# A two-layer decoder in FP32: the last feed-forward in three BF16 parts, its weights loaded earlier, and the order of work in the dense cross-attention

## The edit

In the sparse self-attention the load of the second context group is issued ahead of the loads of x. In the dense cross-attention the slots begin earlier, x and q are projected up to three slots earlier, the output is turned and projected later, the loads for later parts are issued one every two quads, and the values of quad n - 1 are weighed directly behind the scores by query of quad n + 5 and ahead of everything else of the slot. The weights of the last feed-forward are loaded during the relative cross-attention. In the last feed-forward x and the hidden layer are each split in three BF16 parts (the value rounded, the rest rounded, the rest of that), the signs are BF16, every product is made once for each part into the same PSUM bank, and each sequence's up product runs two sequences ahead of its down product. ScalarE makes the first part, GpSimd the second, VectorE the rests and the third.

```diff
@@ -741,11 +741,10 @@
                 sp.dma_start(to, source).then_inc(keyed_loaded[i // 2], 16)
                 if i == 1:
                     load_group(0)
+            load_group(1)
             for i in range(1, B // X_GROUP):
                 these = slice(i * X_GROUP, (i + 1) * X_GROUP)
                 sp.dma_start(x[:, these, :], a["x"][these].rearrange("b s e -> s b e")).then_inc(x_loaded[i], 16)
-                if i == 1:
-                    load_group(1)
             for to, source in prefetch:
                 sp.dma_start(to, source).then_inc(prefetched, 16)
             for n, (kind, g, i, j) in enumerate(units):
@@ -1196,7 +1195,7 @@
     NQ = 4
     QUADS = B * NQ
     LEAD = 5
-    FIRST, END = -10, QUADS + 6
+    FIRST, END = -13, QUADS + 8
     KC = CTX // 3
     NC = CTX // KC
     DV = D + 1
@@ -1254,21 +1253,22 @@
             b, i = n // NQ, n % NQ
             if is_quad(n + LEAD):
                 pairs += [("query", n + LEAD, 0), ("query", n + LEAD, 1)]
-            if i == 1 and is_batch(b - 1):
+            if i == 0 and is_batch(b + 3):
+                miscs += [("q", b + 3)]
+            if i == 1 and is_batch(b - 2):
+                miscs += [("out", b - 2)]
+            if i == 2 and is_batch(b - 1):
                 miscs += [("back", b - 1)]
-            if i == 2 and is_batch(b - 1):
-                miscs += [("oT", b - 1)]
             if i == 2 and is_batch(b + 3):
                 pairs += [("k", b + 3, 0)]
-                miscs += [("x", b + 3)]
             if i == 3 and is_batch(b + 1):
                 miscs += [("max", b + 1)]
-            if i == 3 and is_batch(b + 3):
-                miscs += [("q", b + 3)]
+            if i == 3 and is_batch(b - 1):
+                miscs += [("oT", b - 1)]
+            if i == 3 and is_batch(b + 4):
+                miscs += [("x", b + 4)]
             if i == 3 and is_batch(b + 1):
                 pairs += [("v", b + 1, 0)]
-            if i == 3 and is_batch(b - 1):
-                miscs += [("out", b - 1)]
             if is_quad(n):
                 pairs += [("key", n, 0), ("key", n, 1)]
         pair_of, misc_of = {u: i for i, u in enumerate(pairs)}, {u: i for i, u in enumerate(miscs)}
@@ -1346,19 +1346,19 @@
                 load_context(b)
             for n in range(FIRST, QUADS):
                 b, i = n // NQ, n % NQ
-                if n == 2:
-                    for to, source in prefetch:
-                        sp.dma_start(to, source).then_inc(prefetched, 16)
+                if n >= NQ and n % 2 == 1 and n // 2 - NQ // 2 < len(prefetch):
+                    to, source = prefetch[n // 2 - NQ // 2]
+                    sp.dma_start(to, source).then_inc(prefetched, 16)
                 if i == 0 and is_batch(b + 2):
                     place_k(b + 2)
                 if i == 0 and is_batch(b + CONTEXTS) and b >= 0:
                     load_context(b + CONTEXTS)
                 if i == 2 and is_batch(b + 3):
                     swap_k(b + 3)
+                if i == 0 and is_batch(b + 3):
+                    swap_q(b + 3)
                 if i == 3 and is_batch(b + 1):
                     place_max(b + 1)
-                if i == 3 and is_batch(b + 3):
-                    swap_q(b + 3)
             sp.wait_ge(prefetched, 16 * len(prefetch))
 
         @block.tensor
@@ -1482,23 +1482,24 @@
                     turn_max(b + 1)
                 if is_quad(n + LEAD):
                     scores_by_query(n + LEAD)
-                if i == 1 and is_batch(b - 1):
+                if is_quad(n - 1):
+                    weigh_values(n - 1)
+                if i == 0 and is_batch(b + 3):
+                    project_q(b + 3)
+                if i == 1 and is_batch(b - 2):
+                    project_out(b - 2)
+                if i == 2 and is_batch(b - 1):
                     turn_back(b - 1)
-                if i == 2 and is_batch(b - 1):
-                    turn_output(b - 1)
                 if i == 2 and is_batch(b + 3):
                     project_k(b + 3)
-                    project_xT(b + 3)
-                if i == 3 and is_batch(b + 3):
-                    project_q(b + 3)
+                if i == 3 and is_batch(b - 1):
+                    turn_output(b - 1)
+                if i == 3 and is_batch(b + 4):
+                    project_xT(b + 4)
                 if i == 3 and is_batch(b + 1):
                     project_v(b + 1)
                 if is_quad(n):
                     scores_by_key(n)
-                if i == 3 and is_batch(b - 1):
-                    project_out(b - 1)
-                if is_quad(n - 1):
-                    weigh_values(n - 1)
 
         @block.scalar
         def _(act):
@@ -1535,6 +1536,8 @@
                 wait_pair(act, ("v", b, 0))
                 if b >= 2:
                     act.wait_ge(av_done, NQ * (b - 1))
+                else:
+                    act.wait_ge(ones_ready, 2)
                 source = banks(("v", b, 0))
                 nc.scalar.copy(v_one[:, b % 2, 0:2, :, 0:D], source[:KC, 0, :].rearrange("p (t h d) -> p t h d", t=2, h=H))
                 nc.scalar.copy(v_one[:, b % 2, 2, :, 0:D], source[:KC, 1, 0:E].rearrange("p (h d) -> p h d", h=H)).then_inc(
@@ -1565,18 +1568,18 @@
                     wait_misc(act, ("out", b - 1))
                 nc.scalar.copy(oT[:], ps_m[:, 0:EC * S].rearrange("p (c s) -> p c s", c=EC)).then_inc(misc_act, 1)
 
-            act.wait_ge(ones_ready, 2)
             for n in range(FIRST, END):
                 b, i = n // NQ, n % NQ
-                if i == 2 and is_batch(b - 1):
-                    take_oT(b - 1)
+                if i == 0 and is_batch(b + 3):
+                    take_q(b + 3)
                 if i == 2 and is_batch(b + 3):
                     take_k(b + 3)
-                    take_xT(b + 3)
                 if i == 3 and is_batch(b + 1):
                     take_max(b + 1)
-                if i == 3 and is_batch(b + 3):
-                    take_q(b + 3)
+                if i == 3 and is_batch(b - 1):
+                    take_oT(b - 1)
+                if i == 3 and is_batch(b + 4):
+                    take_xT(b + 4)
                 if i == 3 and is_batch(b + 1):
                     take_v(b + 1)
                 if is_quad(n):
@@ -1654,16 +1657,16 @@
                     row_max(n + LEAD, 1)
                     if (n + LEAD) % NQ == 3:
                         add_old((n + LEAD) // NQ)
-                if i == 0 and is_batch(b - 2):
+                if i == 1 and is_batch(b - 2):
+                    add_residual(b - 2)
+                if i == 2 and is_batch(b - 1):
+                    normalise(b - 1)
+                if i == 2 and is_batch(b + 3):
+                    turn_q(b + 3)
+                if i == 3 and is_batch(b - 2):
                     norm.apply(nc, dve, b - 2)
-                if i == 1 and is_batch(b - 1):
-                    normalise(b - 1)
-                if i == 0 and is_batch(b + 2):
-                    turn_q(b + 2)
                 if i == 3 and is_batch(b + 3):
                     turn_k(b + 3)
-                if i == 3 and is_batch(b - 1):
-                    add_residual(b - 1)
 
         @block.gpsimd
         def _(pool):
@@ -1683,12 +1686,12 @@
             nc.gpsimd.memset(v_one[:], 1.0).then_inc(ones_ready, 1)
             for n in range(FIRST, END):
                 b, i = n // NQ, n % NQ
-                if i == 0 and is_batch(b + 2):
-                    add_q(b + 2)
+                if i == 2 and is_batch(b + 3):
+                    add_q(b + 3)
                 if i == 3 and is_batch(b + 3):
                     add_k(b + 3)
-                if i == 3 and is_batch(b - 1):
-                    norm.gpsimd(nc, pool, b - 1, passed)
+                if i == 1 and is_batch(b - 2):
+                    norm.gpsimd(nc, pool, b - 2, passed)
...
@@ -2184,6 +2187,10 @@
                     fetch_rel(b + 1, quad - 2)
                 if n >= 1:
                     fetch_band(n - 1)
+                if n >= QUADS // 2 and n % 4 == 0 and (n - QUADS // 2) // 4 < len(prefetch):
+                    to, source = prefetch[(n - QUADS // 2) // 4]
+                    sp.dma_start(to, source).then_inc(prefetched, 16)
+            sp.wait_ge(prefetched, 16 * len(prefetch))
...
@@ -2528,206 +2535,292 @@
-def ffn_binary(nc, shared, name, a, out):
+def ffn_binary_weights(buf, a):
+
+    w = {"w1": buf.sb("w1", [P, EC, HID]), "bias1": buf.sb("bias1", [P, FC]), "w1_rows": buf.sb("w1_rows", [P, FC, E]),
+         "w2": buf.sb("w2", [P, FC, E]), "w2_rows": buf.sb("w2_rows", [P, EC, HID]), "bias2": buf.sb("bias2", [S, E])}
+    loads = [(w["w1"][:], a["L1_ffn_w1T"].rearrange("(c p) n -> p c n", p=P)),
+             (w["bias1"][:], a["L1_ffn_b1"]),
+             (w["w1_rows"][:], a["L1_ffn_w1"].rearrange("(c p) n -> p c n", p=P)),
+             (w["w2"][:], a["L1_ffn_w2T"].rearrange("(c p) n -> p c n", p=P)),
```

(244 more changed lines are left out.)

46 lines of the change are left out of this document (1 added, 45 removed).

## The program it belongs to

```python
# layer 0, cross-attention: 16 heads of 16, queries from x, keys and values from the context
Q, K, V = heads(x @ W_q.T), heads(ctx @ W_k.T), heads(ctx @ W_v.T)
Q, K = apply_rope(Q), apply_rope(K)
attn = softmax(einsum('bhqd,bhkd->bhqk', Q, K) / sqrt(16))
x = layernorm(x + merge(einsum('bhqk,bhkd->bhqd', attn, V)) @ W_o.T)
...
# layer 1, feed-forward: 256 -> 1024 -> 256, weights by sign and one mean size a row
binarize = lambda w: mean(abs(w), axis=1, keepdims=True) * sign(w)
h = gelu(x @ binarize(w1).T + b1)
x = layernorm(x + h @ binarize(w2).T + b2)
```

## Where the time went without the edit

| what | before |
|---|---|
| time, median of 3 | 1918.6 us (1914.16 to 1919.35) |
| profiled execution, its time and its span | 1915.82 us, 1914.0 us |
| busy over the span: PE, DVE, ACT, POOL | 1702.0, 1310.3, 1000.8, 762.4 us |
| 560 to 850 us (dense cross-attention), PE busy of 290 us | 257.34 us |
| 1805 to 1914 us (last feed-forward), PE, DVE, ACT, POOL busy of 109 us | 102.94, 29.41, 44.86, 26.18 us |
| load of l1ff_w, first piece of the chain that ended last | 1774.69 us, 5.42 us long |
| first scores by query, first and last scores by key (l0xa) | 533.3, 555.5, 870.5 us |

### Its profile

One profiled execution on the slowest core, in us unless ns is written; L12 is line 12 of the kernel. 1 busy time (PEld: TensorE's weight loads), 2 busy tenths in 40 slices (PEclk: granted clock), 3 DMA queues, 4 the chain that ended last, 5 costly groups with the idle time before them and its releaser, 6 DMA issues. The chain is left out here.

```text
span 1914.0 us, 48607 instructions
## 1 busy us (share of the span) xinstructions
PE 1702.0 (89%) x16548; PEld 1277.1 (67%) x16548; DVE 1310.3 (68%) x4860; ACT 1000.8 (52%) x3354; POOL 762.4 (40%) x1377
## 2 busy tenths in 40 slices
PE   6999999999768899885998889569999999999698
PEld 5566666666445566554998677457777777776687
DVE  5799999999245555544887677357777777777322
ACT  3566666666223444344333455267676767674343
POOL 2344344344311111101111565166777777776122
PEclk9999999999879999997999999879999999999899
DMA  9533424323342222211100000356666666663200
GB/s 273 181 103 109 139 97 140 113 99 120 112 133 71 74 65 66 68 26 31 12 2 2 1 2 2 93 125 160 167 168 171 170 167 169 170 167 75 96 18 18
DMA packets 215931, 190.20 MB, mean 99 GB/s; under 512 B 148500, under 2 KB 190308, under 8 KB 215684
## 3 DMA queue, kind: packets, MB, share of 16 engines
q1 hardware_dynamic: 192964, 136.08, 25.9%
q10 hardware_dynamic: 22720, 51.00, 9.1%
HBM read 94.42 MB, written 76.28 MB: 89 GB/s over the span
## 5 line engine op out<-in xcount | busy, mean ns | idle before, releaser
L2507 POOL TENSOR_SCALAR l1xa_probs<-l1xa_probs,l1xa_inverse,l1xa_gain 112x282 f32<-112x282 f32 (+2 forms) x768 | 345.6, 471 | 167.9 <-DVE l1xa_inverse L2434 167.7
L1598 DVE TENSOR_REDUCE l0xa_less_old<-l0xa_ps_r 112x2 f32<-112x750 f32 x128 | 114.3, 935 | 117.9 <-PE l0xa_ps_r L1418 117.9
L2361 ACT ACTIVATE l1xa_probs<-l1xa_ps_s,l1xa_neg_max 112x282 f32<-112x282 f32 (+1 forms) x512 | 191.7, 385 | 0.0
L1142 POOL TENSOR_TENSOR l0sa_probs<-l0sa_kept,l0sa_exps 128x448 f32<-128x448 f32 x64 | 65.0, 1016 | 262.5 <-issue 190.8
L1086 DVE MATCH_REPLACE8 l0sa_left<-l0sa_top,l0sa_left 128x112 f32<-128x112 f32 x672 | 166.9, 258 | 0.7 <-issue 0.5
L2441 DVE COPY l1xa_probsT<-l1xa_ps_r 128x448 f32<-128x448 f32 x256 | 143.5, 616 | 23.6 <-PE l1xa_ps_r L2246 21.8
L2361 ACT ACTIVATE l1xa_probs<-l1xa_text,l1xa_neg_max 112x77 f32<-112x77 f32 x256 | 93.2, 364 | 118.2 <-DVE l1xa_neg_max L2426 118.2
L2246 PE MATMUL l1xa_ps_r<-all_ident,l1xa_probs 112*96 112x112 f32 (+2 forms) x1024 | 133.6, 276 | 19.4 <-DVE l1xa_probsT L2441 7.7
L896 PE MATMUL l0sa_ps_r<-l0sa_audio,ctxp_w_k_audio 128*128 128x282 f32 x512 | 138.4, 410 | 4.3 <-ACT l0sa_values L1038 4.1
L1084 DVE MAX8 l0sa_top<-l0sa_left 128x8 f32<-128x112 f32 x672 | 136.1, 261 | 0.4
L904 PE MATMUL l0sa_ps_r<-ctxp_w_v_audio,l0sa_audio 128*126 128x512 f32 (+1 forms) x288 | 135.7, 599 | 0.4
(11 more groups left out here) (270 smaller groups left out, 3996.1 us busy)
## 6 DMA issues: line engine op xcount, KB each, us to landing
scratch_k<-l0sa_keys SPq DMA_DIRECT2D x32, 750.0 KB, 4.1
l1xa_kT<-scratch_k ACTq DMA_DIRECT2D x64, 375.0 KB, 4.5
scratch_v_audio<-l0sa_values SPq DMA_DIRECT2D x32, 504.0 KB
scratch_rel<-l1xa_rel SPq DMA_DIRECT2D x32, 444.5 KB, 6.6
l1xa_v<-scratch_v_audio ACTq DMA_DIRECT2D x32, 384.0 KB
l1xa_skew<-scratch_rel SPq DMA_DIRECT2D x32, 269.5 KB, 3.5
scratch_spread<-l1xa_probs SPq DMA_DIRECT2D x64, 134.8 KB, 5.5
l0xa_context<-in_ctxT SPq DMA_DIRECT2D x16, 375.0 KB, 3.7
```

The lines of the kernel that those rows point to most:

```text
L1598: nc.vector.tensor_reduce(less_old[:, b % 2, first:first + NQ + 1:NQ], banks(("query", n, half))[:S, :, 0:CTX], AX_X, ALU.max, negate=True ...
L2361: last = nc.scalar.activation(probs[:, n % PROBS, h, to:end], sources[j], ACT.Exp, bias=neg_max[:, n % 2, j, h:h + 1], accum_out=total[:, ...
L2507: last = nc.gpsimd.tensor_scalar(at, at, inverse[:, n % 2, j, h:h + 1], gain[:, j:j + 1], ALU.mult, ALU.mult)
```

## Timing with the edit

Run time went up by 0.8%.

The changed kernel takes 1930.6 us, the median of 5 runs from 1929.3 to 1934.0, beside 1914.2 us for the kernel before in the 5 runs that it is compared with. The ratio is 1.008 (95% interval 1.0061 to 1.0098): 0.8% slower, where 1910 us had been forecast, and above the range's end of 1926 us.

The account below looks back on a forecast made before the run. Dense cross-attention was taken as bound by TensorE and its three bank pairs, the last feed-forward by TensorE before the change. From 1918.6 us, + 24 - 3 - 31 + 1 gave about 1910 us, range 1896 to 1926.

Parts of the forecast that it names:

- the cost of the empty gap: Dense cross-attention: taking weighing and output projection out of the exponentials' gap costs 1.6 us a batch, +24 us in 15 batches.
- the fill: Dense cross-attention, before the first scores by key: the earlier projection of q returns perhaps 3 us.
- the pace of the last feed-forward: Last feed-forward: 5.9 us a batch in place of 7.42, -1.5 us in each of 15 batches, -23 us.
- The products: Last feed-forward on TensorE: three BF16 parts take 2.6 us up, 2.7 down and 0.2 turning, 5.5 us a batch.
- this relay: Last feed-forward: ScalarE, VectorE and GpSimd take 7.0 us a batch, giving back only 14 us, time 1927 us; slower had 0.22.
- The head and the tail of that stage: Last feed-forward: prefetched 5.42 us load, overlapped sign work and last two batches without up products bring -8 us more.
- + 1: Stage before the last feed-forward: the prefetch of weights may cost 1 us.

## Looking back

### Why the prediction was wrong

**The main cause of the slower kernel is the place of the weighing in the dense cross-attention.** With the weighing alone put back behind the scores by key, and all else as changed, the kernel took 1885.4 us in place of 1930.6. Both score products take turns in three pairs of PSUM banks, and the scores by query must have the pair that the first exponentials of the last scores by key empty. Those exponentials start 0.96 us behind the scores by key and take 0.73 us, so 1.83 us pass between the two score products whatever TensorE has to do. The kernel before hid 0.78 us of weighing in that gap. The change left it empty in three quads of four, with only the 0.26 us of transposing the row maxima in the fourth, and TensorE's wait for the exponentials rose from 9.6 to 48.5 us. With exponentials of only half the scores, 0.28 us shorter each, the same 56 waits were 0.27 us shorter each and the kernel took 1910.6 us, 20.0 us less: the wait for the bank pair is the mechanism.

**This half of the prediction held in its mechanism.** It put the cost of the empty gap at 1.6 us a sequence (its own terms, 4.0 less 2.3 us of idle time, give 1.7) and 24 us in all, less 3 us of the fill, the time up to the first scores by key. The measured steady sequence grew by 1.95 us, from 20.77 to 22.72 us (scores by key of the same quad at 715.29 and 738.01 us). The sequences near both ends changed by -1.6 to +3.5 us, so that from the first to the last projection of v the growth is 24.2 us; that this meets the 24 us is partly luck. The stretch of scores by key grew by 30.4 us and the fill shrank by 5.0 us: +25.4 us where +21 were forecast. What was left out is the end of the stage. There no scores by query are left, the weighing follows straight on the exponentials that it needs, and four waits of up to 1.4 us came to 4.9 us.

**The gap that the weighing was moved into needed little more cover.** Between the scores by query and the scores by key VectorE's maxima had cost 25.6 us before. The change's other moves put a small product or a projection there in every quad, so that with them and the weighing in its old place that wait was 5.9 us. In the kernel before, with the weighing alone moved, the wait for the maxima fell from 25.6 to 12.5 us, but that for the exponentials rose from 9.6 to 34.5 us and the time to 1947.2 us, 33.1 us above the kernel before: the move costs in either order.

**The step that failed is the pace of the last feed-forward.** The prediction gave it 5.9 us a sequence in place of 7.42, as the work of TensorE and VectorE with small waits, which with the earlier loads and the shorter ends was to bring 31 us. The stage went from 147.0 to 138.1 us, 8.9 us. The products were sized well: 2.38 us up and 2.58 us down by the weight loads, where 2.6 and 2.7 us had been estimated. The first three sequences did go at 5.18 us from down product to down product. But after them a sequence took 7.08 us, since TensorE no longer sets the pace. The limit is a loop of two engines: VectorE's statistics, then GpSimd's root (0.43 and 0.80 us), its sum of x and bias (0.72 us) and the cast that makes the second part of the first half of the hidden layer (0.56 us), then VectorE's third parts, its work on x, the residual and the next statistics. Both rests were ready at 1867.65 us, and GpSimd came to them at 1868.72. The prediction added VectorE's work to 5.3 us and allowed 0.6 us for waits; VectorE was busy 4.9 us a sequence (41.70 of 60 us) and waited for the rest, 1.66 us of it in one place. It did name this relay, at 7.0 us a sequence, 14 us given back and 1927 us in all, as the strongest way to the other side, and took it for the less likely one. GpSimd's own list of work was in the code, and 1.95 us of it stood ahead of the part that VectorE waited for. With GpSimd's second parts of the hidden layer moved ahead of the root and the sum, a sequence took 6.51 us and the kernel 1927.8 us; with the sum behind the second part of x as well, 6.32 us and the kernel 1923.1 us. Neither reached 5.9, and in both one instruction of VectorE's took 0.4 to 0.5 us longer beside GpSimd's sum.

**The head and the tail of that stage brought nothing.** The load of 5.42 us left the head, and 8 us were forecast for head and tail together. The first down product starts 30 us behind the last weighing of the stage before, in both kernels (1767.0 to 1797.0, 1794.0 to 1823.7 us), and behind the start of the last down product the changed kernel takes 12.0 us where the kernel before took 9.3. The signs, the means and the parts of the first two sequences stand in one line on VectorE, and TensorE's first and third up products took 4.64 and 4.15 us in place of 2.5, with a granted clock of 0.63 from 1800 to 1812 us and 0.83 from 1812 to 1826 us. By the Trainium skill (TensorE: Matmul & The Clock Gate, Part 1: The HAM clock gate) the engine's clock is gated by how busy it has been, at 1.2 or 2.4 GHz; this trace agrees, as TensorE was busy 4.63 of the 12 us of the stretch at 0.63.

**The sum.** Forecast +24 - 3 - 31 + 1 = -9 us; in the two traces it was +30.4 - 5.0 - 8.9 + 1.6 = +18.1 us. Of the miss of 27 us, 22 are the last feed-forward's. By the medians the kernel changed by +16.4 us, from 1914.2; the forecast had started from 1918.6 us, so the time of 1930.6 us lies only 20.6 us above the 1910 forecast, while the change was missed by 25 us.

### What to carry to other kernels

Where matmuls share a ring of PSUM banks, list for each gap between two users of a bank how long its reader needs and what fills the gap; work moved from one gap to the other is paid in full where the one it leaves becomes bound by the reader, and gains only what the other really waited for. When a product is cut in parts that other engines must make, add up the loop through those engines in the order of their programs, with everything that stands ahead of the part waited for, and not each engine's busy time: here that sum gave 7.1 us where the busiest engine had 5.5. Moving work out of such a loop only shows the next one, so size the gain by the second longest loop.

### What the runs showed of the hardware

VectorE and GpSimd held each other up. In the changed kernel GpSimd's cast of a 128x224 block took 0.37 us at 1805.67 us, beside a reduction on VectorE, and 1.30 us when it started at 1808.84 us, 0.14 us into a VectorE instruction of 1.22 us; it ended 0.22 us behind it:

```profile
1808.70 1.22 DVE L2700 TENSOR_SCALAR l1ff_negative<-l1ff_w 128x2048 f32<-128x2048 f32 x1
1808.84 1.30 POOL L2792 CAST l1ff_x_parts<-l1ff_x_rest 128x224 bf16<-128x224 f32 x1 [2.80 <-DVE l1ff_x_rest L2714]
```

The other way round, the 0.39 us subtraction of the third part of x took 0.91 us when it started 0.10 us into GpSimd's sum of 0.76 us, in the kernel whose sum stands behind the second part of x. The Trainium skill (SBUF — State Buffer, Who interferes with whom) says that the two engines share a port pair, that a VectorE instruction with two inputs in SBUF contends with a GpSimd instruction that reads SBUF, that `tensor_scalar` can contend too, in a mode that uses both ports, and that the one that issues first has the pair for the whole instruction. The subtraction is of the first kind. The VectorE instruction ahead of the cast is a `tensor_scalar` with one input, so only the second kind can fit it; in which mode it ran the trace does not show. Both cases agree with the order: the later one ended 0.22 and 0.25 us after the earlier.

A fall of TensorE's clock came on top of its idle time. With the weighing alone moved in the kernel before, the granted clock was 0.63 from 672 to 676 us, behind 4 us in which TensorE had been busy 2.97 us. The weighing there took 1.35 us, and the same one a sequence later, at a granted clock of 1.00, took 0.78 us:

```profile
673.64 1.35 PE L1448 MATMUL l0xa_ps_o<-l0xa_probsT,l0xa_v_one 125*32 125x112 f32 x24
...
696.75 0.78 PE L1448 MATMUL l0xa_ps_o<-l0xa_probsT,l0xa_v_one 125*32 125x112 f32 x24
```

The whole sequence took 23.15 us in place of 21.85. It happened in two of the steady sequences only, and why in these is open: the changed kernel, in which TensorE was idle for more of the time, kept a granted clock of 1.00 from 660 to 860 us.
